# Transformer layer on one core: three moves in the written order of work (first batch's rounding, last batch's step, third maxima)

## The chip, the core and the metric

The kernel runs on one core of a Trainium2 chip. Five engines work side by side, each in its own program order: TensorE (PE in the profile, its weight loads are PEld), VectorE (DVE), ScalarE (ACT), GpSimd (POOL) and SyncE (SP), which here issues every transfer. They meet only at semaphores. The metric is device time in microseconds (us) of one execution; lower is better.

## The reference, cut to what matters

```python
xn = layernorm(x)                                   # x: 8 batches x 256 tokens x 256, float32
kqv = xn @ Wqkv + bqkv                              # 16 heads of 16
scores = einsum('bsnh,btnh->bnst', k, q) / 4
scores = triu(scores) - 10000 * tril(ones, k=-1)    # masked entries stay as -10000 (no -inf)
attn = softmax(scores)
out = einsum('bnkq,bknh->bqnh', attn, v) @ Wo + bo
# second branch: xn / input_scale, clipped to +-448, rounded to float8, times scale, @ weight.T
result = x + out + ffn
```

## The kernel before, in words

One batch is a sequence of 256 tokens. Its work is cut into six **slots** (`SLOTS`), half the heads in slots 0 to 2 and the other half in 3 to 5. For each slot there are two products on TensorE: `phase1` gives scores with queries on partitions, from which VectorE takes row maxima (`maxima`, one `TENSOR_REDUCE row_max` a slot); `phase2` gives the transposed scores less the maximum, which ScalarE turns into `probs` (`exponentials`). GpSimd then zeroes the masked part (`causal`, the `AFFINE_SELECT` on `probs`), and TensorE multiplies with v (`values`). The two score products read `q_stack` and `k_stack`, which hold q and k split into three bf16 parts; the third-level parts are made by `rest1` (VectorE, `q_rest` and `k_rest`) and `split` (GpSimd), and SyncE's transfers lay them into the stacks. The row maxima, split in three as well by `negate_and_split` (VectorE, `neg`), are transposed and laid into `q_stack` by a transfer from `max_rows`.

The batches are pipelined by hand. Step n (`all_steps`, from `FIRST` = -1 to `LAST` = 9) does `phase1` and the maxima of batch n+1, `phase2`, exponentials, `causal` and values 0 to 2 of batch n, values 3 to 5 and the norm of the attention output of batch n-1, and normalises and projects batch n+2. So step -1 has only maxima of batch 0, step 0 is the first full step, steps 0 to 5 also make q and k of batch n+2, and step 7 (`B - 1`) is that of the last batch, with no next batch. The order on each engine is what its `run(st)` writes; nothing is scheduled by a tool.

The float8 branch has four VectorE operations and four on GpSimd: `clip_x` (`x_over`, `x_clip`), `magnitude_x` (`x_exp`, `x_big`), and `round_x` (`x_sum` x2, `xq` x2). `residual` (`xb` x2) adds the output bias to x. In the kernel before, batch 0's share of these is done inside step 0: on VectorE between the first and second maxima, on GpSimd between `causal(0, 1)` and `causal(0, 2)`.

PSUM is nearly full: `ps1` takes the scores of phase 1, `ps2` those of phase 2, `pso` the values, and banks A and B serve a fixed sequence of uses (`USES`), each of which waits for the reader of the use before. In steps other than `FIRST`, `phase1` of a slot waits until the maxima of the slot before have been taken from `ps1`. In step 7 `ps1` and `ps2` are used in turn by phase 2.

Of the kernel before, what the change touches and what calls it, by code (L numbers as in the profile page):

```python
# [27 lines left out]
ALU = mybir.AluOpType  # L28
# [10 lines left out]
B = 8  # L39
# [7 lines left out]
SLOTS = 6  # L47
# [93 lines left out]
def build(nc, x, wqkv, bqkv, wo, bo, w8, w8_scale, in_scale, out):  # L141
    ctx = ExitStack()
    with ctx:
# [265 lines left out]
        def _(pool):  # L409
# [77 lines left out]
            def run(st):  # L487
                n, p = st.n, st.par
                if st.has(0):
                    causal(n, 0)  # L490
                    causal(n, 1)
                    if st.like == 0:
                        round_x(0, 0)
                        pool.wait_ge(out_bias_ready, 1)
                        for g in range(3):
                            pool.wait_ge(x_landed[g], 16)
                        residual(0)
                    causal(n, 2)
                if st.does("xT"):
                    split(pool, n + 2, p, "q")  # L500
                    split(pool, n + 2, p, "k")
                if st.has(0):
                    causal(n, 3)
                if st.has(1) and st.like > FIRST:
                    round_x(n + 1, 1 - p)
                if st.has(0):
                    causal(n, 4)
                if st.has(1) and st.like > FIRST:
                    residual(n + 1)
                if st.has(0):  # L510
                    causal(n, 5)

            pool.wait_ge(split_ready, 2)
            for qk in "qk":
                split(pool, 1, 1, qk)
            all_steps(pool, run)
# [3 lines left out]
        def _(act):  # L520
# [61 lines left out]

            def run(st):
                n, p = st.n, st.par
                if st.has(0):
                    exponentials(st, n, 0)
# [25 lines left out]
                if st.like == B - 1:  # L612
                    exponentials(st, n, 5)
# [30 lines left out]
        def _(dve):  # L644
# [155 lines left out]
            def run(st):  # L800
# [9 lines left out]
                if st.like == 0:  # L810
                    dve.wait_ge(w8_mm, 1)
                    dve.tensor_copy(w8T[:], pso[:, 0, 1].bitcast(BF16).rearrange("p (k o) -> p k o", k=KT)).then_inc(w8T_ready, 1)
                    dve.wait_ge(bias_mm, 2)
                    dve.wait_ge(proj_landed, 2 * 16)
                    dve.tensor_tensor(out_bias[:], pso[:, 1, 0], bo_all[:], ALU.add).then_inc(out_bias_ready, 1)
# [34 lines left out]
                if st.has(0):  # L850
                    masked_part(n, p)
                if st.has(1):
                    maxima(st, n + 1, 5)
# [45 lines left out]
            dve.wait_ge(floor_ready, 1)  # L899
            all_steps(dve, run)  # L900
# [3 lines left out]
        def _(pe):  # L904
# [232 lines left out]

            def run(st):
# [3 lines left out]
                for i in range(SLOTS if st.like < B else 0):  # L1142
# [6 lines left out]
                    if st.has(0) and st.like < B - 1:  # L1149
                        phase2(st, n, p, i)  # L1150
                    elif st.has(0):
                        for j in ((0, 1) if i == 0 else (i + 1,) if i + 1 < SLOTS else ()):
                            phase2(st, n, p, j)
                    if i > 0 and st.like == B - 1:
                        values(st, n, p, i - 1)
# [16 lines left out]
                    elif i == 3:  # L1172
# [4 lines left out]
                        if st.has(0) and st.like < B - 1:  # L1177
# [43 lines left out]
```

## Time and profile before

| | us |
|---|---|
| runs, median of 2 (lowest, highest) | 205.95 (205.89, 206.01) |
| the profiled execution's own time | 208.99 |
| span of its trace, first to last instruction | 206.9 |
| TensorE busy | 179.5 (87%) |
| VectorE busy | 162.5 (79%) |
| GpSimd busy | 123.0 (59%) |
| ScalarE busy | 98.6 (48%) |
| mean granted TensorE clock | 0.967 |

All times below are from the start of the span. A row's bracket is the idle time of the engine just before it, and what ended it. A matmul group's length includes the pipeline's drain, so groups that follow each other without a wait overlap in the rows.

### The profile page before, as it was taken

Reading aid. Unit: us, or ns where it says so; the run is one execution under the profiler, and the core shown is the slowest. Engines: PE = TensorE matmul, PEld = TensorE weight load, DVE = VectorE, ACT = ScalarE, POOL = GpSimd, SP = SyncE. Lnnn points to the kernel's source line nnn. Section 1 sums busy time; section 2 is a strip of 40 time slices with the busy share of each in tenths; the row PEclk is TensorE's granted clock in tenths of the full one; section 3 lists DMA queues with packets and bytes.
Section 4 is the critical chain, followed back from the end, with each engine's and each line's share of the span. In section 5 each row is a group of like instructions: output and inputs, shape, how many; then the busy total and the mean of one; then the engine's idle time right before and its main releaser. Section 6 shows DMA issues by size and latency. Waiting matters only on the chain.

```text
span 206.9 us, 4702 instructions
## 1 busy us (share of the span) xinstructions
PE 179.5 (87%) x1677; PEld 139.1 (67%) x1677; DVE 162.5 (79%) x344; ACT 98.6 (48%) x169; POOL 123.0 (59%) x245
## 2 busy tenths in 40 slices
PE   4697656599958999999999999999999988997892
PEld 4576445486726778777877787769777856864571
DVE  2778988999892699879987998799879977860551
ACT  2514221166433645564566546544764464447510
POOL 6710700069992499459945993599359937655400
PEclk9999988589996999999999999999999999999999
DMA  4799986403600263127212521362136110010003
GB/s 170 205 315 209 216 205 175 97 2 106 185 20 3 58 177 84 52 55 191 72 53 80 159 79 55 83 180 57 54 83 190 44 51 2 6 44 12 0 3 101
DMA packets 23673, 20.35 MB, mean 98 GB/s; under 512 B 2547, under 2 KB 23395, under 8 KB 23651
## 3 DMA queue, kind: packets, MB, share of 16 engines
q1 hardware_dynamic: 23651, 20.06, 36.2%
q8 instruction: 14, 0.23, 0.5%
q14 instruction: 8, 0.07, 0.1%
HBM read 3.48 MB, written 2.10 MB: 27 GB/s over the span
## 4 chain that ended last, share of the span: by engine, by line
PE 60%; POOL 9%; DVE 9%; SPq 8%; DMA 4%; issue 4%; ACT 4%; ACTq 0%; POOLq 0%
SPq L358 7%; PE ps L963 7%; PE bankB L1013 6%; PE pso L988 6%; PE bankA L1075 6%; PE bankB L1021 5%; PE pso L994 3%; DVE row_max L730 3%; POOL probs L462 3%; DMA q_stack<-max_rows 3%; PE ps L935 3%; PE bankB L1042 2%; PE ps L942 2%; PE bankB L1003 2%; PE ps L940 2%
## 5 line engine op out<-in xcount | busy, mean ns | idle before, releaser
L462 POOL TENSOR_SCALAR_AFFINE_SELECT probs<-probs 128x256 f32<-128x256 f32 x128 | 52.5, 439 | 58.0 <-ACT probs L531 57.9
L730 DVE TENSOR_REDUCE row_max<-ps 128x4 f32<-128x1024 f32 (+1 forms) x48 | 58.1, 1217 | 9.5 <-PE ps L942 8.5
L531 ACT ACTIVATE probs<-ps 128x1024 f32<-128x1024 f32 x48 | 49.0, 1027 | 33.3 <-PE ps L963 27.0
L963 PE MATMUL ps<-q_stack,k_stack 99*128 99x256 bf16 x128 | 20.4, 286 | 1.2 <-DMA q_stack<-max_rows 0.7
L940 PE MATMUL ps<-k_stack,q_stack 96*128 96x128 bf16 x128 | 19.4, 229 | 2.1 <-DVE row_max L730 2.1
L942 PE MATMUL ps<-k_stack,q_stack 125*128 125x128 bf16 x128 | 19.4, 229 | 0.0
L1013 PE MATMUL bankB<-xT,wqk_sb 128*128 128x256 f32 x64 | 17.7, 424 | 1.7 <-ACT xT L581 1.7
L555 ACT ACTIVATE o_raw<-pso 128x512 f32<-128x512 f32 x16 | 9.6, 598 | 19.3 <-PE pso L994 19.3
L988 PE MATMUL pso<-probs,v_sb 128*32 128x256 f32 x256 | 17.8, 386 | 0.8 <-POOL probs L462 0.8
L935 PE MATMUL ps<-k_stack,q_stack 125*128 125x128 bf16 x128 | 10.6, 230 | 8.0 <-DMA k_stack<-k_parts 5.5
L1013 PE MATMUL bankA<-xT,wqk_sb 128*128 128x256 f32 x64 | 16.5, 405 | 0.0
L935 PEld LDWEIGHTS ps<-k_stack,q_stack 125*128 125x128 bf16 x128 | 8.4, 103 | 11.8 <-DVE row_max L730 8.4
L1021 PE MATMUL bankB<-wqkv_sb,xT 128*128 128x256 f32 x64 | 15.2, 380 | 0.4 <-DVE q_rest L755 0.4
L1013 PEld LDWEIGHTS bankB<-xT,wqk_sb 128*128 128x128 f32 x64 | 12.6, 207 | 4.2 <-ACT xT L581 1.3
L940 PEld LDWEIGHTS ps<-k_stack,q_stack 96*128 96x128 bf16 x128 | 13.0, 103 | 3.4 <-DVE row_max L730 2.6
L963 PEld LDWEIGHTS ps<-q_stack,k_stack 99*128 99x128 bf16 x128 | 11.3, 102 | 4.6 <-issue 1.9
L942 PEld LDWEIGHTS ps<-k_stack,q_stack 125*128 125x128 bf16 x128 | 13.2, 103 | 1.4 <-issue 0.3
L1013 PEld LDWEIGHTS bankA<-xT,wqk_sb 128*128 128x128 f32 x64 | 12.6, 205 | 1.8
L1075 PE MATMUL bankA<-wo_sb,oT 128*128 128x256 f32 x56 | 13.7, 381 | 0.0
L755 DVE SCALAR_TENSOR_TENSOR q_rest<-bankB,bqk_col,q_parts 128x256 f32<-128x256 f32 x16 | 7.0, 479 | 7.8 <-ACT q_parts L540 7.8
L1021 PEld LDWEIGHTS bankB<-wqkv_sb,xT 128*128 128x128 f32 x64 | 11.5, 190 | 2.1 <-issue 0.8
L472 POOL TENSOR_TENSOR x_sum<-x_clip,x_big 128x256 f32<-128x256 f32 x16 | 12.5, 799 | 0.0
(130 smaller groups left out, 357.2 us busy)
## 6 DMA issues: line engine op xcount, KB each, us to landing
q_stack<-q_parts SPq DMA_DIRECT2D x48, 128.0 KB
k_stack<-k_parts SPq DMA_DIRECT2D x48, 128.0 KB
out_dram<-y SPq DMA_DIRECT2D x8, 256.0 KB, 2.1
x_all<-in_L_attn_x_dram SPq DMA_DIRECT2D x1, 1536.0 KB, 10.6
k_stack<-fixed_k SPq DMA_DIRECT2D x3, 256.0 KB
q_stack<-fixed_q SPq DMA_DIRECT2D x3, 256.0 KB
x_all<-in_L_attn_x_dram SPq DMA_DIRECT2D x2, 256.0 KB, 2.8
wqkv_sb<-in_L_attn_Wqkv_dram SPq DMA_DIRECT2D x1, 512.0 KB, 3.6
```

Of the source, the lines that this page charges most:

```text
L358: sp.dma_start(stack[i:PROD:BLOCKS, b % STACKS].rearrange("d (h o) t -> d h (o t)", o=2), parts[qk][:, b % 2, part].rearrange("p o t -> p ...
L462: ins = pool.affine_select(out=v[:, lo:lo + 2], in_=v[:, lo:lo + 2], compare_op=ALU.is_ge, fill=0.0, base=0, pattern=[[0, 2], [1, P]], cha ...
L531: act.activation(probs[:, i, :], ps[:], ACT.Exp, scale=SCALE).then_inc(exp_done, 1)
L730: dve.tensor_reduce(dst, src, AX_X, ALU.max).then_inc(max_done, 1)
L935: mm = pe.matmul(ps[:, h * P:h * P + P], q_stack[0:K_MAX, b % STACKS, hh, 0:P], k_stack[0:K_MAX, b % STACKS, hh, 0:P], start=True, stop=True)
L940: pe.matmul(ps[:, h * S:h * S + P], q_stack[0:PROD, b % STACKS, hh, P:S], k_stack[0:PROD, b % STACKS, hh, 0:P], start=True, stop=True)
L942: mm = pe.matmul(ps[:, h * S + P:h * S + S], q_stack[0:K_MAX, b % STACKS, hh, P:S], k_stack[0:K_MAX, b % STACKS, hh, P:S], start=True, sto ...
L963: mm = pe.matmul(ps[:, h * S:h * S + S], k_stack[0:K_SOFT, b % STACKS, hh, 0:P], q_stack[0:K_SOFT, b % STACKS, hh, :], start=True, stop=True)
L988: mm = pe.matmul(pso[32 * q:32 * q + 32, half, j, :], v_sb[:, par, 0, HALF * half + 4 * j + q, :], pr[:, q * S:q * S + S], start=(j == 0), ...
L1013: mm = pe.matmul(dst[:, m * S:m * S + S], wqk_sb[:, k, col:col + P], xT[:, par, k, :], start=(k == 0), stop=(k == KT - 1))
L1021: mm = pe.matmul(dst[:, t * D:t * D + D], lhsT[:, k, t * P:t * P + P], rhs[:, k, :], start=(k == 0), stop=(k == KT - 1))
L1075: mm = pe.matmul(dst[:, t * D:t * D + D], oT[:, 1 - st.par, k, t * P:t * P + P], wo_sb[:, k], start=(k == 0 and t == 0), stop=(k == KT - 1 ...
```

## The change

Three moves; no operation is added or removed.

1. **Batch 0's float8 and residual work.** VectorE does `clip_x(0, 0)` before the first step, and the copy of `w8T`, `magnitude_x(0, 0)` and the sum `out_bias` between the maxima of step -1. GpSimd does `round_x(0, 0)` and `residual(0)` before the first step. `residual(1)` goes behind `causal(0, 5)`.
2. **Third maxima.** In every step with a next batch, `maxima(n + 1, 2)` comes ahead of `rest1` for q (that is only another order where the step makes a q: steps 0 to 5).
3. **Step 7.** TensorE and ScalarE get an order of their own, `no_next_batch`: two phase-2 products ahead of a value product instead of one, o's transposes earlier, and batch 7's feed-forward product and suffix sums ahead of its third value product.

```diff
@@ gpsimd
                     causal(n, 0)
                     causal(n, 1)
-                    if st.like == 0:
-                        round_x(0, 0)
-                        pool.wait_ge(out_bias_ready, 1)
-                        for g in range(3):
-                            pool.wait_ge(x_landed[g], 16)
-                        residual(0)
                     causal(n, 2)
...
-                if st.has(1) and st.like > FIRST:
+                if st.has(1) and st.like > 0:
                     residual(n + 1)
                 if st.has(0):
                     causal(n, 5)
+                if st.like == 0:
+                    residual(1)
...
+            round_x(0, 0)
+            pool.wait_ge(out_bias_ready, 1)
...
+            residual(0)
             all_steps(pool, run)
@@ scalar
+            def no_next_batch(st):
+                n = st.n
+                exponentials(st, n, 0)
+                exponentials(st, n, 1)
+                o_out(n - 1, 1)
+                oT_out(st, n - 1, 0, "A")
+                for i in range(2, SLOTS):
+                    exponentials(st, n, i)
+                o_out(n, 0)
+                oT_out(st, n - 1, 1, "A")
@@ vector
-                if st.like == 0:
+                if st.has(1):
+                    maxima(st, n + 1, 1)
+                if st.like == FIRST:
                     dve.wait_ge(w8_mm, 1)
                     dve.tensor_copy(w8T[:], ...
-                    dve.wait_ge(bias_mm, 2)
-                    dve.wait_ge(proj_landed, 2 * 16)
-                    dve.tensor_tensor(out_bias[:], ...
-                    clip_x(0, 0)
                     magnitude_x(0, 0)
-                if st.has(1):
-                    maxima(st, n + 1, 1)
                 if st.has(1) and FIRST < st.like < EARLY:
                     clip_x(n + 1, 1 - p)
+                if st.has(1):
+                    maxima(st, n + 1, 2)
                 if st.does("xT"):
                     rest1(n + 2, p, "q", "B")
-                if st.has(1):
-                    maxima(st, n + 1, 2)
...
+                if st.like == FIRST:
+                    ... out_bias (between maxima 4 and 5)
...
+            clip_x(0, 0)
             all_steps(dve, run)
@@ tensor
+            def no_next_batch(st):
+                n, p = st.n, st.par
+                phase2(st, n, p, 0)
+                phase2(st, n, p, 1)
+                for j in range(SLOTS // 2, SLOTS):
+                    values(st, n - 1, 1 - p, j)
+                transpose_norm_o(st, n - 1, 0)
+                phase2(st, n, p, 2)
+                phase2(st, n, p, 3)
+                values(st, n, p, 0)
+                transpose_o(st, n - 1, 1, "A")
+                phase2(st, n, p, 4)
+                values(st, n, p, 1)
+                phase2(st, n, p, 5)
+                pe.wait_ge(quant_pool, 2 * n + 2)
+                tokens_by(take(st, "A", "ffn"), xq[:, p], w8T[:]).then_inc(ffn_mm, 1)
+                suffix(st, n, p)
+                values(st, n, p, 2)
+                transpose_norm_o(st, n - 1, 1)
+                values(st, n, p, 3)
+                transpose_o(st, n, 0, "B")
+                values(st, n, p, 4)
```

GpSimd, at the border between the preparation and step 0 (L462 is `causal`, L472 and L477 `round_x`, L484 `residual`, L299 and L302 `split`), as a difference:

```order
 L299 TENSOR_SCALAR k_parts<-k_rest 128x512
 L302 TENSOR_TENSOR k_parts<-k_rest,k_parts 128x256 x2
-L462 AFFINE_SELECT probs<-probs 128x2x128 x4
 L472 TENSOR_TENSOR x_sum<-x_clip,x_big 128x256 x2
 L477 TENSOR_TENSOR xq<-x_sum,x_big 128x256 x2
 L484 TENSOR_TENSOR xb<-x_all,out_bias 128x256 x2
+L462 AFFINE_SELECT probs<-probs 128x2x128 x4
 L462 AFFINE_SELECT probs<-probs 128x256 x4
```

Six operations stood between the second and the third slot's `causal` and now stand ahead of the first.

VectorE before, in step 0 between the first and the second maxima:

```order
L812 COPY w8T<-pso 128x512
L815 TENSOR_TENSOR out_bias<-pso,bo_all 128x256
L708 TENSOR_SCALAR x_over<-xT,inv_in_scale 128x512
L712 TENSOR_SCALAR x_clip<-x_over 128x512
L716 TENSOR_SCALAR x_exp<-x_clip 128x512
L719 TENSOR_SCALAR x_big<-x_exp 128x512
L730 TENSOR_REDUCE row_max<-ps 128x4
```

VectorE now, from the last preparation to step -1 (other line numbers, same functions):

```order
L721 TENSOR_SCALAR x_over<-xT,inv_in_scale 128x512
L725 TENSOR_SCALAR x_clip<-x_over 128x512
L743 TENSOR_REDUCE row_max<-ps 128x8
L743 TENSOR_REDUCE row_max<-ps 128x4
L827 COPY w8T<-pso 128x512
L729 TENSOR_SCALAR x_exp<-x_clip 128x512
L732 TENSOR_SCALAR x_big<-x_exp 128x512
L743 TENSOR_REDUCE row_max<-ps 128x4
```

Five of the six operations stand before step -1's third maxima; `out_bias` follows between its fifth and sixth.

TensorE before, in step 7 from its third phase-2 product on (L963 and L968 are `phase2`, L988 and L994 `values`, L1053 the transposes of o, L1021 the feed-forward product):

```order
L968 MATMUL ps<-q_stack,k_stack 128x128 x8
L988 MATMUL pso<-probs,v_sb 32x256 x4
L963 MATMUL ps<-q_stack,k_stack 128x256 x4
L988 MATMUL pso<-probs,v_sb 32x256 x4
L963 MATMUL ps<-q_stack,k_stack 128x256 x4
L994 MATMUL pso<-probs,v_sb 32x128 x8
L1053 MATMUL bankA<-ident,o_raw 128x128 x4
L1021 MATMUL bankA<-w8T,xq 128x256 x4
L968 MATMUL ps<-q_stack,k_stack 128x128 x8
L988 MATMUL pso<-probs,v_sb 32x256 x4
```

TensorE now, from the same product on (L982 and L977 `phase2`, L1002 and L1008 `values`, L1067 transposes of o, L1035 feed-forward, L1056 to L1058 `suffix`):

```order
L982 MATMUL ps<-q_stack,k_stack 128x128 x8
L977 MATMUL ps<-q_stack,k_stack 128x256 x4
L1002 MATMUL pso<-probs,v_sb 32x256 x4
L1067 MATMUL bankA<-ident,o_raw 128x128 x4
L977 MATMUL ps<-q_stack,k_stack 128x256 x4
L1002 MATMUL pso<-probs,v_sb 32x256 x4
L982 MATMUL ps<-q_stack,k_stack 128x128 x8
L1035 MATMUL bankA<-w8T,xq 128x256 x4
L1056 MATMUL bankB<-v_sb,later 128x256
L1057 MATMUL bankB<-v_sb,ones 128x256
L1058 MATMUL bankB<-v_sb,later 128x256
L1008 MATMUL pso<-probs,v_sb 32x128 x8
```

Each product that needs a result of ScalarE or GpSimd now has at least one group more between it and the product that started that result.

## Rows read from the trace of the kernel before

**Rows 1.** The page: span and number of instructions.

```profile
span 206.9 us, 4702 instructions
```

**Rows 2.** Chain of waits, end of step 0: start us, us, what.

```profile
59.91 1.41 POOL xb L484 x2
61.32 1.47 POOL probs L462 x4
```

**Rows 3.** Timeline of GpSimd, step 0: start us, us, operation [idle before, releaser].

```profile
41.79 1.12 POOL L462 TENSOR_SCALAR_AFFINE_SELECT probs<-probs 128x256 f32<-128x256 f32 x2 [15.57 <-ACT probs L531]
...
45.00 1.76 POOL L472 TENSOR_TENSOR x_sum<-x_clip,x_big 128x256 f32<-128x256 f32 x2
46.84 1.41 POOL L477 TENSOR_TENSOR xq<-x_sum,x_big 128x256 bf16<-128x256 f32 x2
48.21 1.78 POOL L484 TENSOR_TENSOR xb<-x_all,out_bias 128x256 f32<-128x256 f32 x2
```

**Rows 4.** Timeline of TensorE, steps 0 and 1.

```profile
41.30 0.31 PE L940 MATMUL ps<-k_stack,q_stack 96*128 96x128 bf16 x1
...
62.93 0.67 PE L994 MATMUL pso<-probs,v_sb 128*32 128x128 f32 x16 [2.24 <-POOL probs L462]
...
64.87 0.31 PE L940 MATMUL ps<-k_stack,q_stack 96*128 96x128 bf16 x1
...
66.96 1.99 PE L1013 MATMUL bankB<-xT,wqk_sb 128*128 128x256 f32 x8
```

**Rows 5.** Timeline of VectorE, steps -1 to 1.

```profile
29.13 2.35 DVE L730 TENSOR_REDUCE row_max<-ps 128x8 f32<-128x1024 f32 x2 [0.92 <-PE ps L935]
32.21 1.23 DVE L730 TENSOR_REDUCE row_max<-ps 128x4 f32<-128x1024 f32 x1 [0.73 <-PE ps L942]
...
39.31 1.23 DVE L730 TENSOR_REDUCE row_max<-ps 128x8 f32<-128x1024 f32 x1
...
40.96 0.42 DVE L812 COPY w8T<-pso 128x512 bf16<-128x512 bf16 x1
...
43.57 1.22 DVE L730 TENSOR_REDUCE row_max<-ps 128x4 f32<-128x1024 f32 x1
...
59.98 1.21 DVE L730 TENSOR_REDUCE row_max<-ps 128x8 f32<-128x1024 f32 x1
```

**Rows 6.** Busy time by stretch: stretch, engines, granted clock (PEclk), DMA share, GB/s.

```profile
63.00:65.00 2.00, 2.00 (x24) 1.71 (x25) 0.00 (x0) 0.98 (x2) 0.50 (x2) 0.60 0.00 0
```

**Rows 7.** One line's instructions, L742: durations in ns, minimum/median/maximum.

```profile
L742 DVE TENSOR_TENSOR neg<-neg x16: 174/325/595, 33.7 to 182.0; 128x16 f32<-128x16 f32 x16
```

**Rows 8.** Timeline of VectorE, step 3.

```profile
110.72 0.88 DVE L755 SCALAR_TENSOR_TENSOR q_rest<-bankB,bqk_col,q_parts 128x256 f32<-128x256 f32 x2 [1.23 <-ACT q_parts L540]
```

**Rows 9.** Timeline of TensorE, step 3.

```profile
106.61 0.22 PE L940 MATMUL ps<-k_stack,q_stack 96*128 96x128 bf16 x1
...
107.82 1.99 PE L1013 MATMUL bankB<-xT,wqk_sb 128*128 128x256 f32 x8
...
110.06 0.22 PE L942 MATMUL ps<-k_stack,q_stack 125*128 125x128 bf16 x1
...
112.79 0.62 PE L935 MATMUL ps<-k_stack,q_stack 125*128 125x128 bf16 x8 [0.28 <-DVE row_max L730]
...
113.68 1.89 PE L1021 MATMUL bankB<-wqkv_sb,xT 128*128 128x256 f32 x8
```

**Rows 10.** Timeline of TensorE, step 7 and the first of step 8.

```profile
188.21 0.60 PE L963 MATMUL ps<-q_stack,k_stack 99*128 99x256 bf16 x4 [0.57 <-issue]
189.09 0.64 PE L988 MATMUL pso<-probs,v_sb 128*32 128x256 f32 x8 [0.28 <-POOL probs L462]
...
190.73 0.65 PE L994 MATMUL pso<-probs,v_sb 128*32 128x128 f32 x16 [0.46 <-POOL probs L462]
...
192.59 0.60 PE L1021 MATMUL bankA<-w8T,xq 128*128 128x256 bf16 x4 [0.62 <-DVE o_sum L778]
...
197.99 0.64 PE L994 MATMUL pso<-probs,v_sb 128*32 128x128 f32 x16
```

More of the change, by code:

```diff
@@ L515, in _ @@
                 split(pool, 1, 1, qk)
+            round_x(0, 0)
+            pool.wait_ge(out_bias_ready, 1)
+            for g in range(3):
+                pool.wait_ge(x_landed[g], 16)
+            residual(0)
             all_steps(pool, run)
@@ L581, in xT_out @@
                 act.activation(xT[:, par], bank["B"][:].rearrange("p (k s) -> p k s", k=KT), ACT.Copy).then_inc(xT_ready, 1)
+            def no_next_batch(st):
[8 more added lines that the diff above has]
+                oT_out(st, n - 1, 1, "A")
             def run(st):
                 n, p = st.n, st.par
+                if st.like == B - 1:
+                    no_next_batch(st)
+                    return
                 if st.has(0):
@@ L611, in run @@
                     exponentials(st, n, 4)
-                if st.like == B - 1:
-                    exponentials(st, n, 5)
                 if st.has(-1):
@@ L809, in run @@
                     negate_and_split(n, 1)
-                if st.like == 0:
+                if st.has(1):
+                    maxima(st, n + 1, 1)
+                if st.like == FIRST:
                     dve.wait_ge(w8_mm, 1)
                     dve.tensor_copy(w8T[:], pso[:, 0, 1].bitcast(BF16).rearrange("p (k o) -> p k o", k=KT)).then_inc(w8T_ready, 1)
-                    dve.wait_ge(bias_mm, 2)
-                    dve.wait_ge(proj_landed, 2 * 16)
-                    dve.tensor_tensor(out_bias[:], pso[:, 1, 0], bo_all[:], ALU.add).then_inc(out_bias_ready, 1)
-                    clip_x(0, 0)
                     magnitude_x(0, 0)
-                if st.has(1):
-                    maxima(st, n + 1, 1)
                 if st.has(1) and FIRST < st.like < EARLY:
                     clip_x(n + 1, 1 - p)
+                if st.has(1):
+                    maxima(st, n + 1, 2)
                 if st.does("xT"):
                     rest1(n + 2, p, "q", "B")
-                if st.has(1):
-                    maxima(st, n + 1, 2)
                 if st.like == EARLY:
@@ L851, in run @@
                     masked_part(n, p)
+                if st.like == FIRST:
+                    dve.wait_ge(bias_mm, 2)
+                    dve.wait_ge(proj_landed, 2 * 16)
+                    dve.tensor_tensor(out_bias[:], pso[:, 1, 0], bo_all[:], ALU.add).then_inc(out_bias_ready, 1)
                 if st.has(1):
@@ L1141, in run @@
                     last_step(st)
-                for i in range(SLOTS if st.like < B else 0):
+                if st.like == B - 1:
+                    no_next_batch(st)
+                for i in range(SLOTS if st.like < B - 1 else 0):
                     if st.has(1):
@@ L1148, in run @@
                             transpose_max(st, n + 1, 0, "B")
-                    if st.has(0) and st.like < B - 1:
+                    if st.has(0):
                         phase2(st, n, p, i)
[L1151 to L1155, printed above, removed]
                     if i == 0 and st.has(-1):
@@ L1176, in run @@
                             transpose_o(st, n - 1, 1, "A")
-                        if st.has(0) and st.like < B - 1:
+                        if st.has(0):
                             for j in range(SLOTS // 2):
```

## The prediction

> **What bounds the kernel now.** I read the chain of waits first, for who holds the end back in each stretch; then the timelines of the engines it names, for what each waits for; then the granted clock by stretch. The profiled execution took 208.99 us, with a span of 206.9 [rows 1]; the 2.09 us around the span I take as fixed. The runs' median, 205.95, is 3.04 lower than the profiled execution. The sum below is made against 208.99, and I carry its difference, not its ratio, over to 205.95; that this may fail is a rival.
>
> Three places matter.
>
> *End of step 0.* The chain runs through GpSimd without a break until its last `causal` of batch 0 [rows 2], and TensorE then waits 2.24 us for it [rows 4]. GpSimd is late because it had six tensor operations of batch 0 inside the step, 45.00 to 49.99 (1.76, 1.41 and 1.78 us) [rows 3], although it had been idle for 15.57 us before its first `causal` of that step [rows 3]. Right behind the wait TensorE runs slow: from the first matmul of phase 1's second slot to q's projection it needs 66.96 - 64.87 = 2.09 us, and the same stretch in step 3 needs 107.82 - 106.61 = 1.21 [rows 4, 9]. The granted clock between 63 and 65 us is 0.60 on average, so part of it was at 1.2 instead of 2.4 GHz [rows 6].
>
> *Steps 0 to 5.* TensorE is busy nearly throughout; the one wait with a length in the rows is 0.28 us ahead of phase 1's fourth slot, for the third `row_max` [rows 9]. VectorE had been idle for 1.23 us before `q_rest`, waiting for ScalarE's part of q, and took the maxima only after it [rows 8].
>
> *Step 7.* TensorE alternates with ScalarE, GpSimd and VectorE and waits four times: 0.57, 0.28, 0.46 and 0.62 us [rows 10].
>
> **The change, part by part.**
>
> *A. Batch 0's work leaves step 0.* On GpSimd the 4.95 us block goes into the idle 15.57 us [rows 3] and costs nothing there as long as VectorE's `x_big` and `out_bias` are made in time. `residual(1)`, 1.41 us in the chain [rows 2], goes behind the last `causal`. So GpSimd is asked for 4.95 + 1.41 = 6.4 us less before that `causal`, which ended at 61.32 + 1.47 = 62.79 [rows 2]. It won't get all that earlier, since it then waits for ScalarE's exponentials. What is late next is VectorE: TensorE may not start phase 1's second slot of step 1 before the `row_max` that starts at 59.98 is done, 61.19 [rows 5]. In the kernel before that was covered by the wait for GpSimd, and phase 1's second slot ran at 64.87 [rows 4]. The gain up to there is 64.87 - 61.19 = 3.68. Then the slow stretch: with no wait of 2.24 us before it I expect the clock to stay at 2.4 GHz, which gives 2.09 - 1.21 = 0.88. Together 4.56.
>
> Against it stands the price on VectorE in step -1. The six operations took from 40.96 to 43.57, 2.61 us [rows 5]; they go where VectorE had 0.92 and 0.73 us of idle time [rows 5], so it comes out of step -1 later by 2.61 - 1.65 = 0.96. It has slack there: the first `row_max` of step 0 ended at 39.31 + 1.23 = 40.54, while TensorE reached the matmul that waits for it at 41.30 [rows 5, 4], 0.76 later. Left are 0.20 us. To this comes company: GpSimd's moved operations now run beside VectorE's small ones. The operation of L742 takes 0.174 us at the least and 0.595 at the most [rows 7]. Bounds for what all four `neg` operations lose by it: nothing, or three times the difference for those with two SBUF inputs, 3 x 0.42 = 1.26. I take 0.3, nearer the quiet end, since most of VectorE's work in step -1 is `row_max`, which reads PSUM and took 1.21 to 1.23 us everywhere [rows 5]. Price 0.5. **A gives 4.56 - 0.5 = 4.1**, bounds 3.1 and 4.6. The transfers of SyncE are none of them moved; those that wait for GpSimd's splits of batch 2 are issued earlier, and the one of `max_rows` in step -1 keeps its place in the queue.
>
> The rule that speaks against this part is in the Trainium skill, page SBUF — State Buffer, section SBUF: two separate sides: VectorE and GpSimd share one port pair, and whichever holds it keeps it for its whole instruction, while the other fully blocks. The maximum in L742's row agrees that VectorE is held up, by less than one GpSimd operation. What the rule would make of the sum is the first rival's price.
>
> *B. Third maxima ahead of `q_rest`.* Slot 2's products are issued by 110.06 + 0.22 = 110.28, and VectorE is idle then [rows 9, 8], so its `row_max` (1.22) can end at about 111.5, more than a microsecond ahead of the 112.79 at which TensorE could start phase 1's fourth slot after its wait [rows 9]. The 0.28 us wait goes. `q_rest` (0.88) then ends at about 112.4 instead of 111.6; its reader in bank B, v's projection, comes at 113.68 [rows 9], 0.28 earlier in the new order, 1.0 after it: hidden. GpSimd's split of q waits for `q_rest` too, but stands behind the third `causal`. `k_rest` follows with ScalarE's part of k, as before. **B gives 6 x 0.28 = 1.7**, for steps 0 to 5. Bounds: 0, if the next result of VectorE is late by as much, and 1.7.
>
> *C. Step 7.* The four waits are 0.57 + 0.28 + 0.46 + 0.62 = 1.93 us [rows 10]. A wait costs more than its idle time, since the group before it drains: phase 1's and phase 2's fourth groups together take 113.68 - 112.79 = 0.89 from start to start when nothing waits, though one alone lasts 0.60 to 0.62 [rows 9, 10], so each break adds about (0.62 + 0.60 - 0.89) / 2 = 0.16; four add 0.66. **C gives 2.6.** With two exponentials ahead, every product of the new order finds its input done when I walk the rows' durations through it, with the last group of values (197.99 [rows 10]) the first whose exponential and `causal` could come close. Bounds: 1.0, if new handovers come up at half the places, and 3.2, if short gaps under the rows' brackets go too. Behind 197.99 the chain to the last output is the same and moves as a whole.
>
> **Sum.** 4.1 + 1.7 + 2.6 = 8.4 us: 208.99 - 8.4 = 200.6 for a profiled execution, 205.95 - 8.4 = 197.55 for the runs. I forecast **197.5 us**.
>
> **Rivals.**
>
> 1. *VectorE is held up in step -1.* No slack (0.96) and the full price of company (1.26) make 2.22 in place of 0.5: A is 2.3, the sum 6.6, the time 199.3. For it: six GpSimd operations beside `neg`, the reciprocals and the normalising. Against: they may well be done before. This is what the skill's port rule would do here; chance 0.13.
> 2. *Step 7 gets new waits*, for `o_raw` or the norm of o at bank A and B: C is 1.0, the sum 6.8, the time 199.15. Chance 0.10.
> 3. *The timed executions don't hold the whole stall.* They are 3.04 us shorter than the profiled one. If that lies in the end of step 0, A shrinks by 3.04: sum 5.4, time 200.6. For it: nothing in the trace tells where the 3.04 are. Chance 0.12.
> 4. *B is given back*, by a later `row_max` or `neg` on VectorE: sum 6.7, time 199.25. Chance 0.08.
> 5. *Several of these together*: under 4.1 gained, over 201.8. Chance 0.05.
> 6. *Slower: TensorE's clock stays at 1.2 GHz through the first full step*, because VectorE's delay lengthens TensorE's idle time ahead of step 0. The slow stretch cost 0.88 us in 2.09 [rows 4, 9], 0.42 a microsecond. To eat the 8.4 it would have to last 20 us more, a whole step, and 30 us more for 210.1 us. That is the point from which it decides. Against: the slow stretch of step 1 was over by 66.96, where q's projection took 1.99 us as in step 3 [rows 4, 9]. Chance 0.02.
>
> **How the numbers follow.** The forecast has 0.50, and by itself reaches from 196.5 (A 4.6, B 1.7, C 3.2) to 198.6. The range goes down to 196.0, for gaps under the brackets and for a slow stretch ahead of step 0 that could end earlier, and up to 200.6, which takes in rivals 1 to 4 at their prices and leaves out 5 and 6. Two per cent, about what a measurement of this kernel tells from no change, is 201.8 and 210.1. Faster by more: the forecast and rivals 1 to 4, 0.93, of which I keep 0.92. Within: 0.06. Slower: 0.02.
>
> **What would show it.** A: GpSimd does `x_sum`, `xq`, `xb` once between 33 and 40 us; no wait of TensorE for `probs` near 60 us; second slot of phase 1 in step 1 some 3 to 4 us earlier; clock 1.00 there. B: no wait for `row_max` at phase 1's fourth slot, steps 0.28 us closer together. C: from the first phase-2 product of step 7 to the last values some 2.6 us shorter. It is wrong if the matmul at 41.30 comes over a microsecond later, if a wait for VectorE opens at phase 1's fifth slot, or if `o_sum` holds bank A in step 7.

## The result, and the profile after

The changed kernel takes **200.96 us** (median of 11 runs, 199.51 to 204.73). The kernel before, run again beside it, had a median of 208.37 (10 runs, 205.89 to 210.04; the two shown ahead of the prediction are the lowest of them). The ratio is **0.9677, with an interval of 0.963 to 0.9725**: 3.2% faster. Ratios leave disturbed runs out, so they are not quite those of the medians. The prediction said 197.5 and a range up to 200.6: the sign is right, the time lies 0.36 us outside the range.

The profiled execution took 200.41 us, its span is 198.4. The page's first lines:

```profile
span 198.4 us, 4702 instructions
PE 175.6 (89%) x1677; PEld 137.2 (69%) x1677; DVE 161.1 (81%) x344; ACT 98.5 (50%) x169; POOL 123.4 (62%) x245
```

GpSimd's timeline, from the end of the preparation to the last `causal` of batch 0 (start us, us, operation, idle time before and what ended it), answers to [rows 3]:

```profile
31.81 1.40 POOL L472 TENSOR_TENSOR x_sum<-x_clip,x_big 128x256 f32<-128x256 f32 x2 [6.90 <-DVE x_big L732]
33.29 1.45 POOL L477 TENSOR_TENSOR xq<-x_sum,x_big 128x256 bf16<-128x256 f32 x2
36.82 1.40 POOL L484 TENSOR_TENSOR xb<-x_all,out_bias 128x256 f32<-128x256 f32 x2 [2.09 <-DVE out_bias L864]
...
56.92 2.44 POOL L462 TENSOR_SCALAR_AFFINE_SELECT probs<-probs 128x256 f32<-128x256 f32 x6
59.33 1.45 POOL L484 TENSOR_TENSOR xb<-x_all,out_bias 128x256 f32<-128x256 f32 x2
```

The six operations lie in idle time, and batch 0's last `causal` ends at 56.92 + 2.44 = 59.36 instead of 62.79. TensorE's timeline, steps 0, 1 and 3:

```profile
37.94 1.04 PE L949 MATMUL ps<-k_stack,q_stack 125*128 125x128 bf16 x8 [1.96 <-DVE row_max L743]
...
41.06 0.31 PE L954 MATMUL ps<-k_stack,q_stack 96*128 96x128 bf16 x1
...
59.58 0.62 PE L1008 MATMUL pso<-probs,v_sb 128*32 128x128 f32 x16
...
60.84 0.22 PE L954 MATMUL ps<-k_stack,q_stack 96*128 96x128 bf16 x1
...
62.05 1.99 PE L1027 MATMUL bankB<-xT,wqk_sb 128*128 128x256 f32 x8
...
107.03 0.61 PE L949 MATMUL ps<-k_stack,q_stack 125*128 125x128 bf16 x8
```

The value product at 59.58 stands where the wait of 2.24 us was [rows 4], now without a bracket; q's projection of step 1 comes at 62.05 instead of 66.96; phase 1's fourth slot of step 3 (107.03) has lost its 0.28 [rows 9]. New is a wait for VectorE at the first group of step 0 (37.94), for step -1's last `row_max`. Step 7, to the last values:

```profile
180.70 0.60 PE L977 MATMUL ps<-q_stack,k_stack 99*128 99x256 bf16 x4
181.23 0.64 PE L1002 MATMUL pso<-probs,v_sb 128*32 128x256 f32 x8
...
183.85 0.60 PE L1035 MATMUL bankA<-w8T,xq 128*128 128x256 bf16 x4
...
189.41 0.65 PE L1008 MATMUL pso<-probs,v_sb 128*32 128x128 f32 x16
```

None of the four waits of [rows 10] is left. Where the 8.5 us between the two spans went, stretch by stretch along TensorE (before, after, in us):

| stretch | before | after | difference |
|---|---|---|---|
| start to phase 1's first group (preparation) | 28.39 | 27.20 | -1.19 |
| from there to phase 1's second slot in step 0 (41.30, 41.06) | 12.91 | 13.86 | +0.95 |
| to q's projection in step 1 (66.96, 62.05) | 25.66 | 20.99 | -4.67 |
| to phase 1's fourth slot in step 6 (171.35, 165.15) | 104.39 | 103.10 | -1.29 |
| to the last values (197.99, 189.41) | 26.64 | 24.26 | -2.38 |
| to the end | 8.91 | 8.99 | +0.08 |

The first line isn't the change's doing: the group waits for a transfer of `k_parts`, the only moved work ahead of it is `clip_x`, which comes last on VectorE there (26.93), and in all traces of this study, of whatever kernel, that group starts between 27.08 and 29.45. So between these two executions the change itself is worth 8.5 - 1.2 = 7.3 us; the medians lie 208.37 - 200.96 = 7.4 apart.

### The profile page after: what moved, and what is told of

Same layout as the page of the kernel before. It is cut to its first block, busy times and chain, and to the rows that moved or that the text cites. A ratio compares the mean times of both kernels' runs of the same rounds, so it can differ in the third digit from the quotient of the medians.

```text
span 198.4 us, 4702 instructions
## 1 busy us (share of the span) xinstructions
PE 175.6 (89%) x1677; PEld 137.2 (69%) x1677; DVE 161.1 (81%) x344; ACT 98.5 (50%) x169; POOL 123.4 (62%) x245
## 4 chain that ended last, share of the span: by engine, by line
PE 72%; DMA 9%; DVE 6%; SPq 4%; POOL 3%; ACT 2%; issue 2%; ACTq 0%
PE bankB L1027 8%; PE pso L1002 8%; PE ps L977 8%; PE bankA L1089 6%; PE bankB L1035 5%; PE bankA L1027 4%; DMA k_stack<-k_parts 4%; SPq L358 4%; PE pso L1008 4%; DMA q_stack<-max_rows 3%; PE ps L949 3%; PE ps L982 3%; PE ps L954 3%; PE ps L956 3%; DVE row_max L743 2%; PE bankB L1056 2%
## 5 line engine op out<-in xcount | busy, mean ns | idle before, releaser
L462 POOL TENSOR_SCALAR_AFFINE_SELECT probs<-probs 128x256 f32<-128x256 f32 x128 | 54.8, 458 | 40.4 <-ACT probs L532 40.2
L977 PE MATMUL ps<-q_stack,k_stack 99*128 99x256 bf16 x128 | 20.0, 282 | 0.7 <-DMA q_stack<-max_rows 0.7
L1002 PE MATMUL pso<-probs,v_sb 128*32 128x256 f32 x256 | 17.5, 386 | 0.0
L1035 PE MATMUL bankB<-wqkv_sb,xT 128*128 128x256 f32 x64 | 15.2, 380 | 0.6 <-DVE q_rest L768 0.6
L1027 PE MATMUL bankA<-xT,wqk_sb 128*128 128x256 f32 x64 | 15.7, 389 | 0.0
L472 POOL TENSOR_TENSOR x_sum<-x_clip,x_big 128x256 f32<-128x256 f32 x16 | 11.2, 722 | 6.9 <-DVE x_big L732 6.9
L977 PEld LDWEIGHTS ps<-q_stack,k_stack 99*128 99x128 bf16 x128 | 11.2, 100 | 3.1 <-DMA q_stack<-max_rows 0.7
L1035 PEld LDWEIGHTS bankB<-wqkv_sb,xT 128*128 128x128 f32 x64 | 11.5, 190 | 2.3 <-issue 1.0
L1027 PEld LDWEIGHTS bankA<-xT,wqk_sb 128*128 128x128 f32 x64 | 12.0, 195 | 1.5
L484 POOL TENSOR_TENSOR xb<-x_all,out_bias 128x256 f32<-128x256 f32 x16 | 11.6, 743 | 2.1 <-DVE out_bias L864 2.1
```

The lines of the kernel that those rows point to most:

```text
L462: ins = pool.affine_select(out=v[:, lo:lo + 2], in_=v[:, lo:lo + 2], compare_op=ALU.is_ge, fill=0.0, base=0, pattern=[[0, 2], [1, P]], cha ...
L484: ins = pool.tensor_tensor(xb[:, t], x_all[:, TB * b + t, :], out_bias[:], ALU.add)
L977: mm = pe.matmul(ps[:, h * S:h * S + S], k_stack[0:K_SOFT, b % STACKS, hh, 0:P], q_stack[0:K_SOFT, b % STACKS, hh, :], start=True, stop=True)
L1002: mm = pe.matmul(pso[32 * q:32 * q + 32, half, j, :], v_sb[:, par, 0, HALF * half + 4 * j + q, :], pr[:, q * S:q * S + S], start=(j == 0), ...
L1027: mm = pe.matmul(dst[:, m * S:m * S + S], wqk_sb[:, k, col:col + P], xT[:, par, k, :], start=(k == 0), stop=(k == KT - 1))
L1035: mm = pe.matmul(dst[:, t * D:t * D + D], lhsT[:, k, t * P:t * P + P], rhs[:, k, :], start=(k == 0), stop=(k == KT - 1))
```

## Experiments

Ratios are to the kernel before, run on the same chip in the same session. The experiments come from four such sessions: e1 to e4; e5, e6, e7 and e9; e8 and e10 to e12; e13 and b1 to b3. The bracket behind a ratio is its 95% interval.

### The parts one by one

*e1_head* has only the move of batch 0's work, *e2_third* only the third maxima's, *e3_last* only step 7's order; *e4_after* is the changed kernel again. Their diffs are pieces of the diff shown above. For e2 it is

```diff
+                if st.has(1):
+                    maxima(st, n + 1, 2)
                 if st.does("xT"):
                     rest1(n + 2, p, "q", "B")
-                if st.has(1):
-                    maxima(st, n + 1, 2)
```

> The kernel before with part A alone (batch 0's rounding and residual ahead of step 0; third maxima and step 7 as before). Theory 1 (the parts add, each worth what the two traces show): 64.87 - 61.06 is what phase 1's second slot of step 1 gained less the 0.28 of part B, plus the slow stretch, less the 1.0 us that step -1 is longer: about 3.4 us gained, ratio 0.984. Theory 2 (the port, or the company of GpSimd, eats most of it): 2 us or less, ratio 0.990 or more. TensorE's wait for probs near 60 us is gone under both.

> The kernel before with part B alone (third maxima ahead of q_rest). Theory 1: steps 1 to 5 lose 0.28 us of wait each but give about 0.08 back to a new wait for GpSimd's last causal; in step 0 GpSimd is the bound, so nothing there: 1.0 to 1.2 us gained, ratio 0.9945. Theory 2 (as I predicted): 6 x 0.28 = 1.7 us, ratio 0.992. Theory 3: given back on VectorE, ratio 1.000.

> The kernel before with part C alone (TensorE's and ScalarE's own order in the last batch's step). Theory 1: 2.4 us gained as in the traces, ratio 0.9885, and no wait of TensorE over 0.2 us in step 7. Theory 2 (new handovers): under 1.5 us.

> The changed kernel again, on the chip of the three parts. If the parts add, its gain is the sum of the other three, 3.4 + 1.1 + 2.4 = 6.9 us, ratio 0.967. If A and B share a wait (step 0's third maxima), 0.3 less than the sum or more. The level: if the 205.95 of the first two runs was a matter of the chip or session, the kernel before will lie near 208 here again and the changed one near 201; if the two were luck, it will scatter from 206 to 210 within this call.

Measured: e1 **0.9884** (0.9831 to 0.9937), e2 **0.9941** (0.9893 to 0.9989), e3 **0.9913** (0.9834 to 0.9992), e4 **0.9679** (0.9558 to 0.9801). Each part alone gains, but less than two per cent. The parts add up to 1.16 + 0.59 + 0.87 = 2.6%, the whole is 3.2%; the intervals are too wide to tell whether the parts help or hinder each other. e1 lies between its two expectations (0.984 and 0.990) and e2's interval holds both of its own (0.9945 and 0.992), so these ratios settle neither. By the traces, e1 needs 64.16 - 28.76 = 35.40 us from phase 1's first group to q's projection of step 1 where the kernel before needs 66.96 - 28.39 = 38.57, e2's steps are 20.43 - 20.10 = 0.33 us closer together, and e3's stretch of step 7 takes 24.23 as in the table. The wait for GpSimd at the end of step 0 is still whole in e3, and yet TensorE runs fast behind it. That wait in e3's timeline:

```profile
62.41 0.64 PE L1006 MATMUL pso<-probs,v_sb 128*32 128x128 f32 x16 [2.27 <-POOL probs L462]
```

and the stretch behind it in e3 (stretch, busy us and instructions of PE, PEld, DVE, ACT, POOL, granted clock, DMA share, GB/s):

```profile
65.00:68.00 3.00, 3.00 (x26) 2.68 (x27) 1.73 (x4) 2.17 (x6) 0.95 (x2) 1.00 0.03 10
```

The clock is 1.00, all of it at 2.4 GHz. So the slow stretch that part A was to take away does not follow the wait in every execution. e3's profiled execution is also the shortest of its twelve, 204.53 us with a median of 207.40.

### Is it there in the kernel before each time?

*b1_before*, *b2_before* and *b3_before* are the kernel before, unchanged, one profiled execution each.

> The kernel before, unchanged, for one more trace. Theory 1 (the level is made by low-clock stretches that an execution has or has not): the time is 204 to 206 us where the clock is 1.00 from 60 to 68 and from 165 to 174 us, and 207 to 210 us where one or both stretches are at 1.2 GHz; 21.5 us between phase 1's fourth slots of steps 0 and 1 in the first case, 23.7 in the second. Theory 2 (the preparation differs): the first group of phase 1 starts over 1.5 us earlier in the short executions, and the steps behind it are alike.

> The kernel before, unchanged, for another trace. Theory 1: 204 to 206 us with the clock at 1.00 behind step 0 and in step 6, 207 to 210 us otherwise. Theory 2: the preparation makes the difference.

> The kernel before, unchanged, for a third trace. Theory 1: 204 to 206 us with the clock at 1.00 behind step 0 and in step 6, 207 to 210 us otherwise. Theory 2: the preparation makes the difference.

They took 209.53, 209.38 and 209.30 us. All three have the wait (2.24 to 2.26) and the slow stretch behind it; b1's row:

```profile
65.00:68.00 3.00, 3.00 (x19) 2.21 (x19) 1.49 (x2) 1.42 (x3) 0.00 (x0) 0.59 0.03 5
```

From phase 1's fourth slot of step 0 to that of step 1 they need 22.97, 23.71 and 22.98 us, the profiled execution shown ahead 23.68, and e3, without the stretch, 21.46. Only part of that difference is the clock: counted from the value product behind the wait, it is 9.00 to 9.03 us in the four and 69.88 - 62.41 = 7.47 in e3, so the slow stretch costs 1.5 us each time. The other 0.7 of the profiled execution shown ahead and of b2 lies ahead of the wait, at a clock of 1.00, and its cause stays open.

None of the three was short, so what makes an execution short could not be seen. Phase 1's first group starts at 28.87, 27.56 and 28.61, and the times differ by 0.2 us all the same: the preparation does not set the time there. Every execution's mean granted clock is known too. Of the 38 further executions of the kernel before that enter the ratios, the 17 with 0.966 or more have a median of 207.53 us, the other 21 of 209.09. So 1.6 us of its spread go with the clock; which stretch that is the mean does not tell, as the profiled execution shown ahead has a mean of 0.967 and the slow stretch too. That the first two runs, at 205.9, lacked this stretch fits, but no trace of an execution so short was caught: it stays open. The Trainium skill (TensorE: Matmul & The Clock Gate, section Part 1: The HAM clock gate) says that the number of matmuls run at the low clock at a kernel's start differs between its runs; b1 to b3 against e3, whose programs are the same up to step 7, show such a difference in the middle of one.

### Which of part A's moves does it?

*e5_gpsimd_stays* is the changed kernel with GpSimd's six operations back inside step 0; `residual(1)` stays behind `causal(0, 5)` and VectorE's share stays in step -1. *e10_residual1_only* is the kernel before with nothing but `residual(1)` moved. *e8_residual1* is the changed kernel with `residual(1)` back ahead.

```diff
@@ e5_gpsimd_stays, gpsimd
                     causal(n, 1)
+                    if st.like == 0:
+                        round_x(0, 0)
+                        ...
+                        residual(0)
                     causal(n, 2)
@@ e10_residual1_only, gpsimd (against the kernel before)
-                if st.has(1) and st.like > FIRST:
+                if st.has(1) and st.like > 0:
                     residual(n + 1)
                 if st.has(0):
                     causal(n, 5)
+                if st.like == 0:
+                    residual(1)
```

> The changed kernel with GpSimd's six operations of batch 0 back inside step 0, while VectorE's stay ahead of it. Theory 1 (GpSimd's relief carries part A): TensorE waits about 2.2 us for probs in step 1 again, and all but parts B and C is lost: 3.5 us gained on before, ratio 0.983. Company: without GpSimd beside them the four neg operations of step -1 take 0.5 instead of 1.2 us, and from phase 1's first to step 0's first group it is 10.1 us instead of 10.7. Theory 2 (what counted was the 2.6 us taken off VectorE in step 0): ratio stays near 0.968.

> The changed kernel with residual(1) back in its old place, ahead of causal(0, 5). Theory 1 (the six operations of batch 0 were the cause): GpSimd ends its last causal of batch 0 by 1.4 us later, 60.8 instead of 59.4, so TensorE waits about 0.6 us for probs in step 1, hidden in part: ratio 0.970. Theory 3 (residual(1) alone carries most of part A): TensorE waits over 1.2 us there and the ratio is 0.978.

> The kernel before with one move: residual(1) behind causal(0, 5). The wait of TensorE for probs near 62 us was 2.24 us and the operation takes 1.41. Theory 1: 0.8 us of wait is left, 1.4 us gained, and where the clock no longer falls behind the wait up to 2 us more: ratio 0.990. Theory 3: the whole of part A, ratio 0.985.

Measured: e5 **0.9662** (0.9623 to 0.970), e8 **0.9631** (0.9578 to 0.9684), e10 **0.9855** (0.9803 to 0.9907). The expectation that e5 would give up half the gain (0.983) fell: it gives up nothing. The number is the one of its other theory, that VectorE's relief in step 0 counts. e10, which leaves VectorE as it was and gains 1.45%, shows that this relief isn't needed for a gain; what it does alone no run tells. e5's GpSimd does the same block and is ready for the third `causal` all the same:

```profile
44.34 1.40 POOL L472 TENSOR_TENSOR x_sum<-x_clip,x_big 128x256 f32<-128x256 f32 x2
45.82 1.41 POOL L477 TENSOR_TENSOR xq<-x_sum,x_big 128x256 bf16<-128x256 f32 x2
47.19 1.41 POOL L484 TENSOR_TENSOR xb<-x_all,out_bias 128x256 f32<-128x256 f32 x2
48.84 1.85 POOL L462 TENSOR_SCALAR_AFFINE_SELECT probs<-probs 128x256 f32<-128x256 f32 x4 [0.24 <-ACT probs L533]
```

It even idles 0.24 us. In e8, which was expected at 0.970, the wait for `probs` is 0.69 instead of 2.24, and the clock behind it is 1.00:

```profile
60.13 0.65 PE L1006 MATMUL pso<-probs,v_sb 128*32 128x128 f32 x16 [0.69 <-POOL probs L462]
```

So the two moves on GpSimd are **two remedies for one wait**: in the changed kernel either can be taken back, and the last `causal` is not late enough to cost anything that these runs resolve. `residual(1)` alone (e10, 1.45%) brings about as much as the whole of part A (e1, 1.16%); they come from two sessions and the intervals overlap, and by the medians of all runs it is 1.1% against 2.1%, so which is larger isn't settled. One caution: in the profiled execution of e10 TensorE was itself later, so the trace shows the last `causal` 1.24 us earlier, counted from phase 1's first group (60.17 + 2.44 - 29.45 = 33.16 against 62.79 - 28.39 = 34.40), but not what would be left of the wait in a quick one.

### The price in step -1, and the clock

*e6_gaps* leaves only `clip_x(0, 0)` ahead and puts VectorE's other operations into its idle times of step 0, GpSimd's around `causal(0, 1)`. *e7_busy* is the changed kernel with transposes that nobody reads, where TensorE would wait:

```diff
@@ e7_busy, tensor
+            def keep_busy(count):
+                pe.wait_ge(rest_ready, 4)
+                for _ in range(count):
+                    pe.transpose(bank["A"][:, 0:P], ident[:], ident[:])
...
                 for i in range(SLOTS if st.like < B - 1 else 0):
+                    if st.like == FIRST and i in (0, 4, 5):
+                        keep_busy(8 if i else 20)
+                    if st.like == 0 and i == 0:
+                        keep_busy(16)
```

*e9_gaps_busy* has both.

> The changed kernel with only clip_x of batch 0 ahead of the steps; magnitude_x, out_bias and w8T go back into step 0, into VectorE's idle 0.9 and 1.8 us, and round_x and residual of batch 0 around causal(0, 1), into GpSimd's idle 1.8 and 2.7 us. Theory 1 (VectorE bounds step -1, price 1.0 us): from phase 1's first group to step 0's first 9.5 us instead of 10.7, 0.5 to 1.0 us faster than the changed kernel, ratio 0.964. Theory 2 (the transfer of max_rows sets when step 0 goes on, so the price was already hidden): TensorE waits over 1 us for it, and the ratio is 0.968 as for the changed kernel.

> The changed kernel with transposes of the identity that nobody reads, put in front of TensorE's waits of step -1 and step 0 (20, 8, 8 and 16 of them). Theory 1 (the two low-clock stretches at the start come from TensorE's idle time before them, and cost time): granted clock 1.00 from 27 to 44 us, phase 1 and 2 groups at 0.44 instead of 0.85 between starts, 1.5 to 2.5 us faster than the changed kernel, ratio 0.958, and less scatter from run to run. Theory 2 (VectorE and the transfers set the pace there anyway): the clock is 1.00 and the ratio within 0.003 of 0.968.

> Both edits. If the clock and VectorE are separate costs, the gains add: ratio 0.954. If the transfer of max_rows is the common bound, no better than the better of the two.

Measured: e6 **0.9643** (0.9597 to 0.969), e7 **0.9568** (0.9516 to 0.9619), e9 **0.9617** (0.9567 to 0.9668). e6 was expected at 0.964 if VectorE's delay counted and at 0.968 if not, and its interval holds both. Its trace decides: from phase 1's first group to the first of step 0 it needs 38.86 - 27.23 = 11.63 us instead of the 9.5 expected and the changed kernel's 10.74. Clearing VectorE's work out of step -1 does not shorten it, since another wait takes its place. TensorE's rows for it, in the kernel before, in e6 and in e9:

```profile
38.26 1.01 PE L935 MATMUL ps<-k_stack,q_stack 125*128 125x128 bf16 x8 [2.37 <-DMA k_stack<-k_parts]
```
```profile
38.86 1.01 PE L952 MATMUL ps<-k_stack,q_stack 125*128 125x128 bf16 x8 [3.43 <-DMA k_stack<-k_parts]
```
```profile
40.28 1.01 PE L952 MATMUL ps<-k_stack,q_stack 125*128 125x128 bf16 x8 [3.47 <-DMA k_stack<-k_parts]
```

The last transfer of batch 1's `k_parts` is what the first group of step 0 waited for before (2.37 us); in the changed kernel VectorE's `row_max` comes later still, and hides it. The transposes in e7 work on the clock, first the changed kernel's row, then e7's, then that of e9, which has the same transposes:

```profile
35.00:45.00 10.00, 7.29 (x45) 5.67 (x46) 8.11 (x19) 2.90 (x5) 2.94 (x6) 0.66 0.30 55
```
```profile
35.00:45.00 10.00, 8.77 (x81) 7.13 (x81) 9.03 (x19) 3.72 (x7) 3.43 (x7) 1.00 0.31 59
```
```profile
35.00:45.00 10.00, 6.53 (x48) 5.29 (x46) 6.64 (x17) 1.77 (x3) 1.72 (x4) 0.73 0.45 76
```

From phase 1's first group of step 0 to that of step 1 e7 needs 18.10 us instead of 19.76. In e9 the transposes are over before the wait of 3.47 us is, and behind it the clock is 0.50 from 40 to 46 us: the two edits do not add (0.954 was expected if they did), and e9 is no better than e7.

### The transfer, and a better kernel

*e11_gaps_busy_late* is e9, *e12_busy_late* is e7, each with SyncE's two transfers of 256 KB that `fixed_in_stack(2)` issues moved behind the one of `max_rows` in step -1. *e13_minimal* asks whether the six operations need to move at all: the kernel before with the other order of step 7, the third maxima, `residual(1)`, the transposes and the late transfers.

```diff
@@ e11, e12, e13, sync
-            fixed_in_stack(2)
             all_steps(sp, run)
...
                 if st.has(1):
                     max_to_stack(n + 1, 1 - p, 0)
+                if st.like == FIRST:
+                    fixed_in_stack(2)
```

> VectorE's and GpSimd's work of batch 0 in the gaps of step 0, TensorE kept busy, and the two 256 KB transfers of the third stack's fixed rows issued behind the first max_rows transfer instead of ahead of it. Theory 1 (those two share the transfer engines with the last k_parts and held up step 0): TensorE's wait of 3.4 us for k_parts falls under 2 us, from phase 1's first group to step 0's first 10 us instead of 12, ratio 0.952. Theory 2 (the landing of k_parts is set by its own issue on SyncE, at 33.3 us): as before this edit, 0.962.

> The changed kernel with TensorE kept busy and the same two transfers late. VectorE bounds step -1 here, so the transfers decide little: ratio 0.957 as without the edit; if it comes to 0.952, the transfers were the bound in most executions here too.

> The kernel before with parts B and C, residual(1) behind causal(0, 5), TensorE kept busy and the two transfers late; batch 0's six operations stay inside step 0 on both engines. Theory 3 (residual(1) is the part of A that counts): ratio 0.950 as with everything moved. Theory 1: GpSimd's last causal is late again once TensorE is not slow in step 0: a wait for probs of 1.5 us or more in step 1, ratio 0.957.

Measured: e11 **0.9495** (0.9434 to 0.9556; median 199.09), e12 **0.9501** (0.9453 to 0.9548; median 198.67), e13 **0.9658** (0.9601 to 0.9716; 201.45). In e11 the wait of 3.47 us for `k_parts` is gone, the clock is 1.00 throughout from 26 to 46 us, and step -1 is 8.91 us long instead of e9's 11.97. Against e9 that is 1.2%, with intervals that don't meet. e12, expected at 0.957 if VectorE sets the pace of step -1, came out at 0.950; but its interval overlaps e7's, and the two traces are equally long from phase 1's first group to the last values (159.86 and 159.71 us), so for e12 a gain by the transfers isn't shown. e12's row at the first group of step 0, and its clock:

```profile
37.53 0.62 PE L950 MATMUL ps<-k_stack,q_stack 125*128 125x128 bf16 x8 [0.20 <-DVE row_max L744]
```
```profile
35.00:45.00 10.00, 8.60 (x82) 7.13 (x82) 8.76 (x19) 4.24 (x8) 3.14 (x6) 1.00 0.26 58
```

Both beat the kernel before by 5%, and the changed one by some 1.8% (0.9501 / 0.9677, from two sessions). That e11 has VectorE's work cleared out of step -1 and e12 has not makes no difference to the time: counted from phase 1's first group, e11 reaches the second slot of step 0 1.58 us sooner (11.67 against 13.25) and that of step 1 no sooner (31.83 against 31.74), for in e11 TensorE waits there for GpSimd, whose block lies in step 0 again:

```profile
58.35 0.64 PE L1012 MATMUL pso<-probs,v_sb 128*32 128x128 f32 x16 [0.85 <-POOL probs L463]
```

e13 is 1.6% behind e12, in another session. Neither of its expectations came (0.950; or 0.957 with a wait for `probs` of 1.5 us or more, which is 0.39). TensorE waits in step 0, for ScalarE, and that one for VectorE:

```profile
41.33 2.12 PE L1028 MATMUL bankB<-xT,wqk_sb 128*128 128x256 f32 x5 [1.32 <-ACT xT L584]
```
```profile
40.59 0.60 ACT L584 ACTIVATE xT<-bankB 128x512 f32<-128x512 f32 x1 [1.69 <-DVE x_over L723]
```

ScalarE may not write the next xT until VectorE's `x_over` of batch 0 has read the last one. Behind the wait the clock is 0.50 from 42 to 44 us, in spite of the transposes. From phase 1's first group to the second slot of step 1 e13 needs 33.35 us where e12 needs 31.74, so this place costs 1.6 us; from there to step 6 the two are alike (101.9 us each), and 1.2 us more go with a low clock in step 6 (0.86 from 164 to 176 us), which e12's trace lacks. So about half of the distance between the two traces is what the operations cost in step 0. That they pay there shows only with the clock kept up; in the kernel as it was it does not. e13 differs from e12 in both VectorE's and GpSimd's share, so which of them counts wasn't told apart.

## Why the prediction missed

**The step that failed is the first one: carrying the difference over to 205.95.** Against the profiled execution the sum gave 208.99 - 8.4 = 200.6, and the profiled one took 200.41. But two runs of 205.9 were not the kernel's level: in the five comparisons the kernel before has medians of 208.37, 210.33, 209.0, 208.94 and 208.9. Of the 3.46 us between 197.5 and 200.96, 208.37 - 205.95 = 2.42 are this, and 8.4 - 7.4 = 1.0 is the sum. The text had named it as a rival (3, chance 0.12, 200.6), but as a stall that the timed executions lack. e1's gain and the three traces of the kernel before, all with the stall, speak against that for the usual execution; it was the two runs that were low, and why they were stays open. The same error the other way round was in reach: with 208.99 for the level the forecast would have been 200.6.

The sum agreed with the profiled execution partly by luck, since 1.19 us of its difference is preparation. Term by term:

- **A, gain: right in kind.** 4.67 in the table, less the 0.28 of step 0's fourth slot, is 4.39, against 4.56. The 0.88 for the part of the slow stretch behind the second slot is right (e3 needs 64.91 - 63.70 = 1.21 for it, as step 3 does); the rest of its 1.5 us lies ahead of that slot and inside the 3.68. But the text took it for granted that the wait brings the low clock, and gave the gain to both moves on GpSimd when one would do (e5, e8, e10).
- **A, price: too small between these two executions.** 0.95 measured, 0.5 taken; within the bounds of 0.2 to 1.46 that its parts give (0.2, and company from nothing to 1.26). TensorE's wait at 37.94 shows it, and VectorE's rows show from where:

```profile
32.90 0.35 DVE L752 SCALAR_TENSOR_TENSOR neg<-row_max,neg_floor 128x16 f32<-128x16 f32 x1
33.28 0.18 DVE L755 TENSOR_TENSOR neg<-neg 128x16 f32<-128x16 f32 x1
33.37 0.70 DVE L757 TENSOR_SCALAR e_arg<-neg 128x16 f32<-128x16 f32 x1
33.99 0.16 DVE L759 TENSOR_TENSOR neg<-neg 128x16 f32<-128x16 f32 x1
```

  The four `neg` operations take 34.07 - 32.90 = 1.17 us beside GpSimd, where they took 0.51 before and take 0.51 in e5, which has GpSimd idle there. So company cost 0.66, not 0.3. The Trainium skill (SBUF — State Buffer, section SBUF: two separate sides) says that VectorE takes the port pair that it shares with GpSimd not only for two SBUF inputs, to which the prediction had applied it, but also in a mode that uses both ports for one input. That the longest of the four has a single input (L757, 0.70 against 0.17) agrees with this; whether it runs in such a mode no row shows. For VectorE's own added work e5, where GpSimd is idle, leaves 13.07 - 12.91 = 0.16, where the text had 0.20.

  The 0.95 has a wide scatter beside it, though. Counted as in the table, the stretch takes 12.73 to 13.93 us in the seven traces without part A (the four of the kernel before, e2, e3, e10) and 13.64 to 14.04 in the four with the whole of it and nothing else in step -1 (the changed kernel, e1, e4, e8). Counted from the start of the span, phase 1's second slot of step 0 comes at 40.57 to 42.19 and at 41.06 to 42.40. A later first group is in part made good by the wait for `k_parts` behind it, so part of the price may be hidden.
- **B: right in kind, 0.1 too much.** Every fourth slot of steps 0 to 5 lost its wait. Taken alone it gives 0.33 a step (e2), a little more than the wait. In this execution of the changed kernel some steps gained only 0.20 (20.43 to 20.23), in e4, the same kernel again, 0.32; sum here 1.29 + 0.28 = 1.57, predicted 1.7.
- **C: right in kind, 0.2 too much.** 2.38 against 2.6, and 26.64 - 24.23 = 2.41 in e3; no new waits (rival 2 didn't come).
- **Slower (rival 6) didn't come.** The clock ahead of step 0 is as low as it was: 0.66 between 35 and 45 us in both kernels, and 1.00 from 60 us on.

Together 4.39 - 0.95 + 1.57 + 2.38 = 7.39 us for the 8.4 of the sum. The largest miss among the terms is the price of A, 0.45.

## To carry to other kernels

A forecast in absolute time needs the level of the kernel before, and two runs don't give it: where the profiled execution differs from them by as much as a third of the expected gain, either level belongs inside the range. When an engine is late by 2 us and a change takes 6 us of work from in front of it, ask which part of that suffices; the rest may be free to stay (e5, e8), though not in every surrounding (e13), and may cost something where it goes. A delay that one takes out may lie over another that ends at almost the same time: clearing VectorE's delay out of step -1 gained nothing while the transfer under it stayed (e6), and with the transfer out of the way it only moved the wait into step 1 (e11).

## What the runs showed of the hardware

- **The low clock behind a short wait comes in some executions and not in others, and costs 1.5 us at one place.** Behind the same wait of 2.24 to 2.27 us in step 1 it came in the four profiled executions of the kernel before, not in e3; in e2, whose wait is 1.63, it was there too. In step 6, behind waits of 0.67 and 0.87, it came in e1, e4, e5, e10 and e13 (0.86 as the mean of 164 to 176 us) and in no other.
- **Matmuls that nobody reads, in the time in which TensorE waits, kept the clock up in e7, and only in part in e9 and e13**: 1.00 instead of 0.66 between 35 and 45 us in e7, and 1.1% of the time (0.9568 against 0.9677, from two sessions, with intervals that barely miss each other). With the same transposes the mean was 0.73 in e9, behind a wait of 3.47 us, and 0.84 in e13, behind one of 1.32.
- **Two transfers of 256 KB issued right behind one of 128 KB on the same queue delay its landing.** In e9 they are issued from 33.36 on, right behind the last of `k_parts`, which lands 7.4 us after its issue began (32.70), and TensorE waits 3.47. In e11 they are issued from 35.12 on, and the group that needs `k_parts` starts at 36.72 without a wait, at most 3.1 us after that issue (33.62). This is one trace of each; with the order of e9 the same landing took 5.8 us in e6.
